# The order of ScalarE's and VectorE's work around the last group of tiles in an attention-sharpening stage

### What is the reference?

```python
def _adj_from_feats(Xa, W1, W2, W3):
    logits = (Xa @ W1) @ W2 @ (Xa @ W3).T
    # per row: sort, softmax, keep the largest until their sum reaches 0.9
    ...
    return jax.nn.softmax(masked, axis=1)

for s in range(2):
    A = _adj_from_feats(Xa, W1, W2, W3)
    Xf = R @ Xf                      # R: row-normalised adj + identity
    Xa = A @ Xa
    Z = Z + (Xf @ U1s[s] + Xa @ U2s[s])
```

### Which lines change?

It acts in the first sharpening alone (`direct`). In the last turn of `group_direct`, ScalarE splits tile 12 before it takes out the result of tile 10, and tile 13 before the result of tile 11. `last_group` then starts with tile 14 and keeps two tiles ahead of the results instead of one. VectorE makes the low half of tile 12 directly after the fourth zeroing of the last search instead of behind the search.

```diff
             def group_direct(q):
+                ends = q == NG - 1
                 for j in range(G):
                     t = G * (q - 1) + j
...
                     if q and j:
+                        if ends and j == G - 1:
+                            unit_out(unit_at(q, j), group_units[q][j])
+                            high_part(t + 1)
                         out_tile(t - 1)
...
-                unit_out(unit_at(q, G - 1), group_units[q][G - 1])
+                if ends:
+                    high_part(G * q + 1)
+                else:
+                    unit_out(unit_at(q, G - 1), group_units[q][G - 1])
                 if q:
                     out_tile(G * q - 1)
...
             def last_group():
                 t = G * (NG - 1)
-                high_part(t)
-                for t in range(t + 1, NT):
+                ahead_by = 2 if direct else 1
+                if not direct:
                     high_part(t)
-                    out_tile(t - 1)
-                out_tile(NT - 1)
+                for t in range(t + ahead_by, NT):
+                    high_part(t)
+                    out_tile(t - ahead_by)
+                for t in range(NT - ahead_by, NT):
+                    out_tile(t)
...
                 if not direct:
                     dve.sem_inc(from_done, 1)
+                elif q == NG - 1:
+                    low_part(G * q)
                 do(v.tensor_tensor(ok[:], top, spread(top_end), ALU.is_gt))
...
-            for j in range(G):
+            for j in range(1 if direct else 0, G):
                 low_part(G * (NG - 1) + j)
```

### Where does the old version spend its time?

The page is one execution under the profiler, slowest core; times in us unless marked ns, Lnnn a source line. Parts: engine busy times, 40 slices in busy tenths (PEclk is TensorE's granted clock), DMA queues, the critical chain, the costliest instruction groups (busy, mean ns, idle before and its releaser), DMA issues. The chain is left out here.

```text
span 2545.7 us, 30847 instructions
## 1 busy us (share of the span) xinstructions
PE 1802.9 (71%) x10790; PEld 1065.3 (42%) x10802; DVE 1748.6 (69%) x4093; ACT 1026.8 (40%) x1298; POOL 146.5 (6%) x178
## 2 busy tenths in 40 slices
PE   3968888885676978898599875290744433099998
PEld 2658878884233433343244454150322211044443
DVE  4668999985654589882333289999999973921441
ACT  2568989885662222322211251441605220311220
POOL 1000000000000121111011010000000002100000
PEclk9979999997888989999799987595866767599999
DMA  6610111113110013346855212220402227100001
GB/s 213 248 59 26 25 29 25 25 29 116 59 42 31 17 39 70 79 91 141 150 163 148 78 19 46 37 50 0 81 13 54 40 50 246 69 17 1 1 1 67
DMA packets 249046, 171.42 MB, mean 67 GB/s; under 512 B 195032, under 2 KB 216408, under 8 KB 245720
## 3 DMA queue, kind: packets, MB, share of 16 engines
q1 hardware_dynamic: 233520, 142.72, 21.1%
q0 software_dynamic: 10960, 25.70, 4.2%
q10 hardware_dynamic: 4448, 1.57, 0.3%
HBM read 77.03 MB, written 50.99 MB: 50 GB/s over the span
## 5 line engine op out<-in xcount | busy, mean ns | idle before, releaser
L1243 PE MATMUL xo_ps_s<-xs,yT_hi_s 128*128 128x512 f16 x1024 | 238.7, 394 | 274.0 <-DMA yT_hi_s<-y_hi_s 274.0
L586 PE MATMUL acc<-VB,A 128*128 x2048 | 376.5, 254 | 75.7 <-DVE off L553 73.4
L586 PE MATMUL acc<-VB,off 128*128 x2048 | 374.7, 255 | 0.0
L461 ACT ACTIVATE step<-A,d_step 128x1024 bf16<-128x1024 f32 x256 | 275.0, 1141 | 36.9 <-DVE A L551 36.0
L1243 PEld LDWEIGHTS xo_ps_s<-xs,yT_hi_s 128*128 128x128 f16 x1024 | 102.6, 101 | 403.8 <-issue 241.9
L586 PEld LDWEIGHTS acc<-VB,A 128*128 128x128 bf16 x2048 | 206.8, 101 | 92.8 <-issue 54.9
L586 PEld LDWEIGHTS acc<-VB,off 128*128 128x128 bf16 x2048 | 203.4, 99 | 2.8
L1511 DVE SCALAR_TENSOR_TENSOR work_s<-AT,mid_i_s 128x2048 f16<-128x2048 f32 x84 | 192.9, 2346 | 0.0
L1064 PE MATMUL o_ps_l<-n_x,M 128*128 128x512 f16 x512 | 112.8, 384 | 106.0 <-ACTq L1070 106.0
L551 DVE TENSOR_TENSOR A<-step,AT 128x2048 bf16<-128x2048 bf16 x128 | 156.0, 1219 | 31.2 <-ACT step L461 31.2
L553 DVE TENSOR_TENSOR off<-AT,A 128x2048 bf16<-128x2048 bf16 x128 | 156.8, 1225 | 4.4
(11 more groups left out here) (380 smaller groups left out, 3230.0 us busy)
## 6 DMA issues: line engine op xcount, KB each, us to landing
adj_rows<-in_adj SPq DMA_DIRECT2D x16, 1024.0 KB, 5.5
adj<-adj_rows SPq DMA_DIRECT2D x16, 512.0 KB, 2.9
A<-s_rows SPq DMA_DIRECT2D x8, 1024.0 KB, 6.9
AT<-adj POOLq DMA_DIRECT2D x16, 512.0 KB, 4.6
enc<-num SPq DMA_DIRECT2D x16, 260.0 KB, 4.6
enc_in<-enc SPq DMA_DIRECT2D x16, 260.0 KB, 2.7
A<-in_x SPq DMA_DIRECT2D x4, 1024.0 KB, 12.8
xs<-in_x SPq DMA_DIRECT2D x1, 4096.0 KB, 16.4
```

Source lines behind the costliest of these rows:

```text
L461: nc.scalar.activation(step[:, k % 2, e, :], s_bc[:, b, half * HALF:(half + 1) * HALF], ACT.Sigmoid, bias=keep["d_step"][:, bass.ds(h * NT ...
L586: return nc.tensor.matmul(acc[j][:, g, :], (on, off)[g][:, (2 * i + k) % SLOTS, e, bass.ts(j, P)], VB[:, h % 2, 4 * i + 2 * k + e, g].rear ...
L1243: nc.tensor.matmul(o_ps[b][:], yT_hi[:, b, k, :], x[:, k, :], start=(k == 0 and s == 0), stop=False)
```

### What were the times without the change?

| | us |
|---|---|
| median of 3 executions | 2543.24 (2543.17 to 2545.43) |
| profiled execution, its own time | 2547.53 |
| profiled execution, span | 2545.7 |
| PE busy in the span | 1802.9 (71%) |
| DVE busy | 1748.6 (69%) |
| ACT busy | 1026.8 (40%) |
| mean granted TensorE clock | 0.865 |

### What happened to the run time?

Run time stayed within half a per cent, down by 0.29%.

| | before | after |
|---|---|---|
| median of 12 executions, us | 2544.84 | 2538.26 |
| lowest to highest, us | 2539.31 to 2554.30 | 2532.95 to 2541.04 |
| ratio to before, 95% interval | | 0.9971 [0.9959, 0.9983] |
| profiled execution, own time, us | 2547.53 | 2540.84 |
| profiled execution, span, us | 2545.7 | 2539.1 |

The interval of the ratio is a gain of 4.3 to 10.4 us on 2544.84, with 7.4 us at its middle; the two medians lie 6.6 us apart.

A forecast was written before the change was run, and what follows sets the result against it. The stage was taken to end by TensorE's chain of products, tiles 12 to 15. Removing 8.27, 2.94 and 1.09 us gives up to 12.3; the loads' collision leaves 6.7, taken as 7.2: 2536.0 us, range 2530.5 to 2541.0.

The forecast's parts named there:

- The early split harms nothing: ScalarE splits tile 12 at about 1143 us instead of 1157.75; tile 10's result is not held up, its product ending at 1146.
- The upper bound of 12.3 us: Gain if TensorE's waits before tiles 12 and 13 and tile 12's slow matmuls all go: up to 12.3 us.
- the 1.09 us: Tile 13's high half, split and issued near 1160 us, comes ahead of need, which removes 1.09 us more.
- The collision with the loads: Tile 13's low half, out at 1167 us, meets GpSimd's weight loads and lands near 1179.5; 6.7 us of gain is left.
- The mis-sized term: After tile 13's low half lands late, its matmuls take 3.6 us, end at 1183, and tile 14 starts there, not at 1189.64.
- way to slower: Tile 13's low and tile 14's high half need 12.6 us each in turn; stage ends 5 to 6 us later, 2549 us.

### Why was the prediction right, and the term that was mis-sized?

The change made the kernel 0.29% faster (ratio 0.9971, interval 0.9959 to 0.9983): 7.4 us by the ratio, 6.6 us by the medians, 2538.26 us against 2544.84 us. Forecast were 2536.0 us, with a range of 2530.5 to 2541.0, and a gain of 7.2 us.

**The main cause.** Before, ScalarE split tile 12 only after it had taken out tile 11's result, though the tile had been ready for 15 us, since VectorE's zeroing ended at 1142.77 us. ScalarE's timeline in the kernel before:

```profile
1156.49 0.69 ACT L1310 ACTIVATE xo_s<-xo_ps_s,rz_s 128x512 f32<-128x512 f32 x1 [9.01 <-PE xo_ps_s L1246]
1157.21 0.63 ACT L1313 ACTIVATE xo_hi_s<-xo_s 128x512 f16<-128x512 f32 x1
1157.75 1.89 ACT L1300 ACTIVATE y_hi_s<-AT 128x2048 f16<-128x2048 f32 x1
```

TensorE therefore waited 8.27 us for the transpose, its granted clock fell to 0.50 (1.2 GHz) meanwhile, and the next 32 matmuls took 10.01 us instead of 7.07. With the split moved ahead, tile 12's product follows tile 11's at once, and its first 32 matmuls take 7.07 us. Moving this one split and nothing else gained 4.78 us between the end of tile 11's product and the end of the stage's last, the full change 4.93 us.

**The early split harms nothing.** The prediction said that no result would be held up, because VectorE's first selection is done at about 1143 us and tile 10's product ends at 1146 us. Confirmed: the split ran at 1142.46 us and tile 10's result was taken out at 1145.73 us, 1.36 us after ScalarE was free for it. The transpose was issued at 1149.36 us (forecast: near 1150).

**The upper bound of 12.3 us.** It was the sum of two waits and one slow stretch, 8.27 + 2.94 + 1.09 us. With GpSimd's loads of the next stage's weights put behind the last product in both kernels, the new order was 11.35 us faster in the stage; the 1.09 us were missing there, since they came from the loads. So the bound stood, and the loads are what kept the full change from it. Putting them last is no gain in itself: it cost 11.8 us behind the last product for 7.7 us inside the stage, and the changed kernel took 2542.32 us with it.

**The collision with the loads.** The forecast was that GpSimd's 2.6 MB of loads stay at 1165 us and meet the transpose of tile 13's low half, which would land near 1179.5 us. They were issued at 1164.98 us; the transpose took 7.19 us to issue, where those ahead of the loads took 1.7 to 2.1 us, and TensorE went on at 1177.91 us, after 4.59 us. With the loads put behind the last product the same transpose took 1.75 us to issue and TensorE did not wait. With VectorE's part of the change undone, the loads came 4.1 us later after the end of tile 11's product; the transpose issued just behind them, now that of tile 14's high half, took 7.91 us to issue and TensorE waited 5.34 us there. It is the time of the loads that chooses which transpose is held. The Trainium skill (DMA: Bandwidth & Descriptors, section "Queues, rings and completion order") says that each DMA engine takes turns between its queues packet by packet. The trace shows no turns, only the packets of GpSimd's queue (q0) and SyncE's (q1) between 1166 and 1180 us, with their MB and the share of the time of 16 engines:

```profile
q0 software_dynamic: 688, 2.62, 59.1%
q1 hardware_dynamic: 4448, 1.31, 43.1%
```

A packet of the loads carried on average some 13 times the bytes of one of SyncE's, so turns by the packet would hold the transposes back; that this is how the loads do it is argued and not shown. That the loads do it is shown, since without them in flight the same transpose was not held.

**The mis-sized term.** Of tile 13's low half, landing late, the prediction said that "its 3.6 us of matmuls end at 1183, and tile 14 starts there". Those 16 matmuls took 6.56 us, because the clock fell in the 4.59 us wait just as it did in the 8.27 us wait before: the granted clock was 0.63 and then 0.52 between 1176 and 1184 us. The prediction charged the slow stretch to the old wait, and to a wait in its way to slower, and left it out for this one. It cost 2.94 us. The transpose landed 1.2 us sooner than forecast (counted from the end of tile 11's product, which lay 0.4 us earlier), which gave part of that back: tile 14 started 28.25 us after tile 11's product ended, where 26.5 had been forecast and 33.18 was the time before. The stage gained 4.9 us instead of the 6.7 forecast (by the prediction's own times it is 6.6, from 1189.64 - 1183). A count of what was given back: 12.30 - 4.59 - 2.94 = 4.77, and the other 0.16 us come from how the profile draws products without a wait between them, each starting some 0.17 us before the last one's end: two waits took this away before, one does now.

**The whole time against the stage.** The middle of the measured gain, 7.4 us, is 2.5 us more than the stage's, but its interval (4.3 to 10.4 us) holds 4.9. That the forecast gain of 7.2 us lies so near to it is in part luck: the prediction took all of it from the stage, which gave 4.9. In the two profiles, whose spans differ by 6.6 us, the next stage's third turn of products begins 6.42 us earlier than before, 0.40 us of this from ahead of the tile 11 product, 4.93 from the stage, and 1.09 from the next stage's first tile, 0.89 of it because that tile's 24 `m_base` matmuls took 6.47 us instead of 7.36. This first tile is not steady: from the stage's first transposes to the start of these matmuls it took 26.9 us before and 26.7 us after, but 23.2 and 22.7 us in the profiles of the two kernels with part of the change. What the next stage adds to or takes from the gain is therefore open.

**The other moves.** Without VectorE's early low half of tile 12 and the earlier split of tile 13, TensorE waits 0.65 us for tile 13's high half; with them it does not, but then waits 0.48 us longer for the low half (4.59 against 4.11 us), and the slow matmuls behind it cost 0.18 us more. From the end of tile 11's product to the stage's last, the full change took 49.14 us, tile 12's split alone 49.29 and the change without VectorE's early low half 49.47, so the three lie within 0.33 us of each other. With the loads out of the way these moves might be worth more; tile 12's split alone with late loads was not run.

**The way to slower.** It needed two transposes in a row at 12.6 us each. This did not happen: tile 14's high half, issued at 1175.70 us behind the slow one, landed after 4.6 us and was there when TensorE came to it.

### What carries over to other kernels?

When an engine with a fixed order prepares the operands and takes out the results of a pipeline, look at each group boundary for an operand that is ready and stands in the order behind a result that is not; one such split moved ahead was worth 4.78 of the 4.93 us that the whole change gained in its stage. When a wait of TensorE is removed, look whether its granted clock fell in it, and if so price it with the slow matmuls behind it (8.27 us cost 11.2); price a new wait in the same way (4.59 us cost 7.5). In each of the four kernels here that issue the bulk loads inside the stage, the transpose issued 1.5 to 1.6 us behind them was held: removing the wait ahead of the loads moved the collision and did not end it.

### What did the runs show of the hardware?

The slow stretch after a wait did not shrink with the wait: 8.27 us and 4.59 us of idle TensorE were both followed by 2.94 us of extra matmul time (10.01 - 7.07 and 6.56 - 3.62), 5.34 us by 2.52 us (9.59 - 7.07, in the change without VectorE's early low half) and 4.11 us by 2.76 us (6.38 - 3.62, with tile 12's split alone). Waits of 1.09 us, in the kernel before, and of 0.65 us, with tile 12's split alone, were followed by none. The Trainium skill (TensorE: Matmul & The Clock Gate, section "Wait — 56ns, not 53.3ns?") gives 215.7 ns from start to start for 512 columns at full clock and 426.7 ns at half; the trace agrees for the first, with (1162.80 - 1155.89) / 32 = 215.9 ns in tile 12's product after the change. The second was not read by itself in any run here.

A transpose of one 128 x 2048 fp16 half took 4.3 to 5.7 us from issue to landing around the last group in the two kernels that issue the weight loads behind the stage's last product, and held the SyncE queue for 1.7 to 3.2 us. Issued 1.5 to 1.6 us behind the first of the loads, in the other four kernels, it took 11.3 to 12.6 us and held the queue for 7.2 to 7.9 us, and what stands behind it in the queue waited too.

GpSimd was slow to go on after the small cross-partition maximum even without the loads. In the changed kernel with the loads behind the last product it began its next subtraction 7.13 us after it, and 3.6 us after ScalarE's result that it needs was there (1174.43 against 1170.87 us). With the loads where they were it stood idle for 11.73 us behind their issue, 10.5 us of it after that result (1178.97 against 1168.50 us). The profile shows no semaphore that it waited for, and times on GpSimd are rough in it. Neither held TensorE up.
